# Four-layer gated cross-attention: the third attention laid out as a line of steps beside the last expert outputs

## The edit

Attention 2 gets a function of its own, `a2_step`. Its steps -3 to 2 are called with the expert outputs 10 to 15, so the scores of tiles 0, 1 and 2 stand behind outputs 13, 14 and 15. Tiles 0 to 3 (the first batch) are transposed three steps and projected two steps ahead, with bank 7 for the projection. Tiles 4 to 7 are normalised, transposed and projected within the step before their scores. The addition of the second batch's expert sum to X moves into step 2 of VectorE.

```diff
     def qbank(l, t):
-        return bank[5][:, P:2 * P] if l == 2 and t >= 2 else bank[6][:, 0:P]
+        return bank[7 if l == 2 and t < TPB else 6][:, 0:P]
...
+    def a2_step(eng, kind, i):
+        first, scores, late = 0 <= i + 3 < TPB, 0 <= i < TILES, TPB <= i + 1 < TILES
+        if kind == "pe":
+            if 0 <= i + 2 < TPB:
+                pe_q(eng, 2, i + 2)
+            if first:
+                pe_xT(eng, 2, i + 3)
+            ahead(eng, kind, 2, i)
+            if scores:
+                pe_scores(eng, 2, i, 0)
+            if late:
+                pe_xT(eng, 2, i + 1)
+            if i == 2:
+                eng.wait_ge(S["xupd"], XDONE["f1"])
+            if i >= 2:
+                pe_turn(eng, 2, i - 2, 0)
+            if late:
+                pe_q(eng, 2, i + 1)
+            if i >= 3:
+                pe_pv(eng, 2, i - 3, 0)
+        if kind == "act":
+            if 0 <= i + 2 < TPB:
+                act_q(eng, 2, i + 2)
+            if first:
+                act_xT(eng, 2, i + 3)
+            ahead(eng, kind, 2, i)
+            if late:
+                act_xT(eng, 2, i + 1)
+            if scores:
+                act_exp(eng, 2, i, 0, half=0)
+            if i >= 2:
+                act_pt(eng, 2, i - 2, 0)
+            if late:
+                act_q(eng, 2, i + 1)
+            if scores:
+                act_exp(eng, 2, i, 0, half=1)
         if kind == "dve":
...
+            if i >= 4:
+                dve_xupd(eng, 2, i - 4)
+            if i == 2:
+                dve_f1_done(eng, 1)
+                eng.memset(mr[:, :, :], -1.0)
+            if late:
+                dve_a_apply(eng, 2, i + 1)
+            if TPB <= i + 2 < TILES:
+                dve_a_stats(eng, 2, i + 2)
+            ahead(eng, kind, 2, i)
+            if scores:
+                dve_max(eng, 2, i, 0)
+            if 1 <= i <= TILES:
+                dve_norm(eng, 2, i - 1, 0)
...
             if kind == "dve":
                 if o == 8:
                     dve_f1_done(eng, 0)
+                if 10 <= o < 10 + TPB:
+                    dve_a_apply(eng, 2, o - 10)
                 if o + 2 < 16:
                     dve_f1_out(eng, o + 2)
-            first2(eng, kind, o)
-        if kind == "dve":
-            dve_f1_done(eng, 1)
+                if 8 <= o < 8 + TPB:
+                    dve_a_stats(eng, 2, o - 8)
+            if o >= 10:
+                a2_step(eng, kind, o - 13)
...
-            attention([2], pe, "pe", -1, 1)
+            for i in range(3, TILES + 1):
+                a2_step(pe, "pe", i)
```

More of the change, by code:

```diff
@@ L641, in pe_turn @@
         pe.wait_ge(S["pt_sb"], u + 2)
-        if l == 2:
-            pe.wait_ge(S["q_sb"], min(t + 4, TILES))
+        if l == 2 and t == 0:
+            pe.wait_ge(S["q_sb"], TPB)
         if u == 0:
@@ L755, in pe_q @@
         pe.wait_ge(S["xt_sb"], TILES * l + t + 1)
-        if l == 2 and t >= 2:
+        if l == 2 and t < TPB:
             pe.wait_ge(S["q_sb"], t)
-            pe.wait_ge(S["pt_sb"], UNIT0[2] + 2 + max(t - 4, 0))
         else:
@@ L815, in attention @@
                     pe_scores(eng, *us[i])
-                if layers == [2] and 2 <= i + 2 < TILES:
-                    pe_q(eng, 2, i + 2)
                 if 2 <= i < n + 2:
@@ L826, in attention @@
                     act_pt(eng, *us[i - 2])
-                if layers == [2] and 2 <= i + 2 < TILES:
-                    act_q(eng, 2, i + 2)
                 if 0 <= i < n:
@@ L1131, in build @@
     A1_REST = 3
-    def first2(eng, kind, o):
-        if kind == "dve":
[L1136 to L1146, removed]
+    def a2_step(eng, kind, i):
[34 more added lines that the diff above has]
+                act_exp(eng, 2, i, 0, half=1)
+        if kind == "dve":
+            if i >= 4:
[12 more added lines that the diff above has]
+                dve_norm(eng, 2, i - 1, 0)
+        if kind == "pool":
+            if late:
+                pool_xbias(eng, 2, i + 1)
+            if TPB <= i + 2 < TILES:
+                pool_ln(eng, ln_index(2, i + 2))
+            ahead(eng, kind, 2, i)
@@ L2074, in _ @@
             for o in range(8, 16):
-                first2(pool, "pool", o)
-            attention([2], pool, "pool", -1, 1)
+                if 10 <= o < 10 + TPB:
+                    pool_xbias(pool, 2, o - 10)
+                if 8 <= o < 8 + TPB:
+                    pool_ln(pool, ln_index(2, o - 8))
+                if o >= 10:
+                    a2_step(pool, "pool", o - 13)
+            for i in range(3, TILES + 1):
+                a2_step(pool, "pool", i)
             a2_tail(pool, "pool")
@@ L2095, in _ @@
             f1_second(act, "act")
-            attention([2], act, "act", -1, 1)
+            for i in range(3, TILES + 1):
+                a2_step(act, "act", i)
             a2_tail(act, "act")
@@ L2113, in _ @@
             f1_second(dve, "dve")
-            dve.memset(mr[:, :, :], -1.0)
-            attention([2], dve, "dve", -1, 1)
+            for i in range(3, TILES + 1):
+                a2_step(dve, "dve", i)
             a2_tail(dve, "dve")
```

## The program it belongs to

```python
x = x + tanh(g_xattn[l]) * xattn_l(layernorm(x), ctx)
x = x + tanh(g_ffn[l]) * ffn_l(layernorm(x))
# attention of layer 2: 4 heads of 32
q = x @ Wq.T ; k = kv @ Wk.T ; v = kv @ Wv.T
attn = softmax(q @ k.T / sqrt(32)); out = (attn @ v) @ Wo.T + bo
```

## The kernel as it stood

| what | value |
|---|---|
| median of 3 runs | 494.37 us (492.51 to 494.65) |
| the profiled execution's own time / its span | 493.45 / 491.7 us |
| TensorE / VectorE / ScalarE busy | 95% / 68% / 53% of the span |
| TensorE on the chain of waits | 83% |
| granted TensorE clock, mean | 0.999 |
| one transpose of a normalised tile (L731) | 0.30 us |
| one query projection (L761) | 0.39 us |
| one turn of probabilities (L648, L649) | 0.60 + 0.27 us |

### One profiled run, no edit

How to read it: one execution, slowest core, us unless ns; L and a number is a source line. 1 busy time by engine, 2 the same in 40 slices (tenths; PEclk the granted TensorE clock), 3 DMA queues, 4 the chain that set the end, 5 groups by cost and what they waited for, 6 DMA issues and landing times.

```text
span 491.7 us, 10956 instructions
## 1 busy us (share of the span) xinstructions
PE 467.9 (95%) x3891; PEld 333.7 (68%) x3895; DVE 336.6 (68%) x934; ACT 261.8 (53%) x915; POOL 106.1 (22%) x231
## 2 busy tenths in 40 slices
PE   8999999999999999998999999997999998999976
PEld 4655688888888888886833344785967674666653
DVE  1555878888999888887764443677975556667633
ACT  3444787888877777766700122415865333444431
POOL 1000011111224222320020001034226011244332
PEclk9999999999999999999999999999999999999999
DMA  8910400000000000001354532340000000000000
GB/s 218 320 63 3 171 1 2 1 2 2 2 1 2 1 1 1 3 0 52 108 157 170 162 107 66 98 117 1 1 1 1 1 1 1 4 3 2 3 24 23
DMA packets 12886, 23.35 MB, mean 47 GB/s; under 512 B 2016, under 2 KB 5056, under 8 KB 12448
## 3 DMA queue, kind: packets, MB, share of 16 engines
q1 hardware_dynamic: 12432, 22.33, 14.6%
q10 hardware_dynamic: 400, 0.31, 0.2%
HBM read 22.05 MB, written 0.59 MB: 46 GB/s over the span
## 4 chain that ended last, share of the span: by engine, by line
PE 83%; DVE 8%; ACT 3%; issue 3%; POOL 3%; POOLq 0%; ACTq 0%; DVEq 0%
PE psum L598 14%; PE psum L668 11%; PE psum L648 6%; PE psum L1180 5%; PE psum L1597 3%; PE psum L1183 3%; PE psum L1511 3%; PE psum L669 3%; PE psum L1498 3%; PE psum L286 2%; PE psum L1360 2%; PE psum L309 2%; PE psum L1690 2%; PE psum L1733 2%; PE psum L323 2%
## 5 line engine op out<-in xcount | busy, mean ns | idle before, releaser
L623 ACT ACTIVATE E<-psum,nm 128x154 f32<-128x154 f32 x288 | 110.2, 394 | 49.2 <-DVE nm L613 26.2
L598 PE MATMUL psum<-G,xT 128*128 128x308 f32 x256 | 82.5, 428 | 0.0
L668 PE MATMUL psum<-VOM,PT 128*128 128x128 f32 x576 | 76.4, 275 | 0.5 <-DVE X L687 0.4
L668 PEld LDWEIGHTS psum<-VOM,PT 128*128 128x128 f32 x576 | 70.0, 192 | 1.0 <-DVE X L687 1.0
L623 ACT ACTIVATION_READ_ACCUMULATOR E<-psum,nm 128x1 f32 x288 | 60.1, 209 | 0.0
L635 DVE TENSOR_TENSOR NM<-E,rr 128x512 f32<-128x512 f32 x72 | 50.0, 694 | 2.5
L655 ACT ACTIVATE PT<-psum 128x640 f32<-128x640 f32 x72 | 50.5, 702 | 1.6 <-PE psum L649 1.6
L598 PEld LDWEIGHTS psum<-G,xT 128*128 128x128 f32 x256 | 41.8, 191 | 10.5 <-issue 5.8
L648 PE MATMUL psum<-cf_sb,NM 128*128 128x128 f32 x288 | 43.7, 274 | 3.8 <-ACT PT L655 2.3
L648 PEld LDWEIGHTS psum<-cf_sb,NM 128*128 128x128 f32 x288 | 34.0, 141 | 19.0 <-issue 9.1
L217 POOL TENSOR_SCALAR ve<-mv 128x1 f32<-128x1 f32 x40 | 8.8, 219 | 143.7 <-DVE mv L213 142.9
(11 more groups left out here) (274 smaller groups left out, 903.6 us busy)
## 6 DMA issues: line engine op xcount, KB each, us to landing
VOM<-r_rows SPq DMA_DIRECT2D x32, 256.0 KB, 3.6
VOM<-r_rows SPq DMA_DIRECT2D x32, 128.0 KB, 3.0
w_sb<-in_w SPq DMA_DIRECT2D x1, 2056.0 KB, 7.2
w_sb<-in_w SPq DMA_DIRECT2D x1, 1610.0 KB, 12.3
w_sb<-in_w SPq DMA_DIRECT2D x1, 1024.0 KB, 10.0
w_sb<-in_w SPq DMA_DIRECT2D x5, 192.0 KB, 7.2
w_sb<-in_w SPq DMA_DIRECT2D x3, 256.0 KB, 6.7
X<-in_x SPq DMA_DIRECT2D x1, 512.0 KB, 12.2
```

The lines of the kernel that those rows point to most:

```text
L598: mm = pe.matmul(dst, lhs, G[l % 2][:, t // TPB, h:h + 2, :], start=True, stop=(l != 1))
L623: a = act.activation(E[:, u % 2, j, 0:KEYS], sview(u)[j // 2][:, (j % 2) * KEYS:(j % 2 + 1) * KEYS], ACT.Exp, bias=nm[:, u % 2, j:j + 1], ...
L668: pe.matmul(o, PT[:, u % 2, j, :], VOM[l % 2][:, t // TPB, 4 * g + j, :], start=(g == 0 and j == 0), stop=False)
```

## On the chip

Slower: a run takes 0.61% more time than it did.

The changed kernel takes 497.03 us (median of 6 runs, 496.22 to 497.6) against 493.99 us before (6 runs, 492.51 to 494.65): 3.0 us more, a ratio of 1.0061 with a 95% interval of 1.0047 to 1.0076. The profiled execution has 497.3 us and a span of 495.5 us.

A forecast was written before the change was run, and what follows sets the result against it. The prediction took TensorE to bound the stretch before the change and a ring of waits to pace the second batch after it. Its terms, -1.8 + 2.7 + 0.6 = +1.5 us, gave 495.9 us, range 493.0 to 498.2.

The forecast's parts named there:

- What bounds the stretch: From the first of the last eight expert outputs to tile 3's scores: TensorE bounds, needing 17.3 us before the change.
- The gain ahead of tile 3: Last eight expert outputs to tile 3's scores: at most 3 us can go, 1.8 us gain expected.
- The ring: Second batch: scores, maximum, exponentials, PT, query and next scores wait in turn, about 3.85 us a step with handover.
- VectorE's added work as the rival pace: Second batch's steps: VectorE gets some 0.7 us more per step, at about 3.6 us; no chance of its own given.
- Tile 4: Second batch: its statistics must wait for the batch's update, a further 0.6 us lost.
- The sum: Whole kernel: -1.8 + 2.7 + 0.6 = +1.5 us, passed on unchanged by what follows tile 7.
- the late steps: Four steps, tiles 3 to 7: 15.4 us instead of 12.7, 2.7 us lost, with 0.6 us more for tile 4.

## Looking back

### Why the time went up, and where the prediction was off

The main cause is a ring of waits that the change closes in the second batch, by the order in which ScalarE serves it. The change projects the query of tile i+1 inside step i, and ScalarE copies it behind half of tile i's exponentials and behind PT, the copy of the turned probabilities. The next scores need that copy, so each step from tile 4 to tile 7 is a closed ring (scores, maximum, exponentials, PT, query, next scores) of 3.92 to 4.04 us, where the kernel before went from scores to scores in 2.81 to 3.03 us with TensorE always busy. The three steps take 11.99 us instead of 8.77. With only ScalarE's order changed, so that the copy comes ahead of the exponentials, the kernel took 494.61 us instead of 497.03, and the stretch from the last eight outputs to tile 7's scores was 30.89 us instead of 32.48. With 30.02 us before, that is 1.59 of the 2.46 us that the stretch lost. (The two medians are 2.4 us apart; runs of like mean granted clock are 1.7 to 1.8 us apart.) The 2.46 us are a net sum: the steps from tile 3 to tile 7 lost 4.01 us, and 1.55 us were gained ahead of them. The order on ScalarE is the largest part of the loss that one edit has shown, and 2.43 us of the 4.01 remain when it is mended.

- *What bounds the stretch.* The prediction took TensorE as the bound before the change and expected a ring through three engines after it. From tile 4 to tile 7 the profiles show just that: TensorE without a gap before, then scores, VectorE's maximum, ScalarE's exponentials, PT and query. Ahead of tile 4 TensorE was less of a bound than the prediction had it: before the change it was busy for 14.49 of the 17.31 us to tile 3's scores and for 3.27 of the 3.94 us of the next step.
- *The gain ahead of tile 3.* Forecast 1.8 us, measured 17.31 - 15.76 = 1.55 us. A run with the first three score products behind the outputs shows 1.08 us of it to be the interleaving; the other 0.47 us came without it, most likely because preparation of the late tiles (4 to 7) had left this stretch. The prediction had said that the change removes little arithmetic here and fills gaps. TensorE's idle time fell only from 2.82 to 2.35 us, and its busy time from 14.49 to 13.41 us. The prediction named ScalarE, VectorE and the batch's update as what would keep TensorE from filling its gaps. The update shows, as a wait of 0.61 us ahead of the turn at 340.50; but from 327.66 to 333.88 us the chain of waits of the changed kernel lies on GpSimd, which the prediction did not name. It works out the scale of the normalisation (ve, rstd) of tiles 0 to 3 there and adds a bias to X:

```profile
327.66 0.56 POOL ve L217
...
333.32 0.56 POOL rstd L219
...
334.43 0.33 PE psum L731
```

  No run tried this stretch with less work on GpSimd.
- *The ring.* Forecast 3.85 us a step, summed from the starts of one step of the kernel before. Measured 3.92, 4.04 and 4.03 us. The excess of the later two has a row: the transpose for the feed-forward part stands ahead of the scores on TensorE and waits for the same query's copy, because both use PSUM bank 6. The kernel before had the late tiles' queries in bank 5. Timeline of the changed kernel:

```profile
353.65 0.30 PE L966 MATMUL psum<-cf_sb,xf 128*128 128x128 f32 x1 [0.49 <-ACT qT L777]
...
353.79 1.26 PE L598 MATMUL psum<-G,qT 128*128 128x308 f32 x4
```

  The transpose ends the wait and the scores start 0.14 us behind it. The Trainium skill says, under "TensorE: Matmul & The Clock Gate", section "Step-by-step: what each phase is for", that only weight loads are pulled forward on this engine and that matmuls stay in program order; by that rule the scores cannot pass the transpose, and the trace agrees, with the transpose at 353.65 and the scores at 353.79. Late queries in a bank of their own were not tried.
- *VectorE's added work as the rival pace.* The prediction put it just below the ring. In the changed kernel VectorE was busy for 3.46, 3.51 and 2.99 us of the three steps. With VectorE's instructions and order unchanged and the query copied earlier, two steps fell to 3.18 and 3.30 us, so VectorE did not set the 3.9 to 4.0 us. In the third step of that run, 4.12 us, it did count: the maximum of tile 5 started 0.61 us after its scores had ended, behind the normalisation work that the change had added.
- *Tile 4.* The prediction added 0.6 us because its statistics must wait for the update of the batch; the step from tile 3 to tile 4 took 4.73 us against 3.94 before, 0.8 us more, of which part was already in the ring's sum. The reason it gave does not hold as stated: in the run with the first three score products behind the outputs, where the update stands two steps earlier, this step still took 4.58 us. In both, tile 4 is normalised, transposed and projected within that one step, and the chain of waits runs through the exponentials and PT of tile 2 to ScalarE's copy of tile 4's transposed rows, which stands behind them, and on to the projection. An order with that copy ahead of them was not tried.
- *The sum.* Forecast -1.8 + 2.7 + 0.6 = +1.5 us; the stretch shows -1.55 + 0.79 + 3.22 = +2.46 us and the medians +3.0 us. The direction and the main mechanism, the ring, held, and 497.03 us lies inside the range of 493.0 to 498.2. The chances were placed less well: 0.56 stood on a change within 0.5% and 0.30 on the outcome that came, slower by over 0.5% (a ratio of 1.0061, though its interval of 1.0047 to 1.0076 reaches below 1.005). The mis-sized terms are the late steps: forecast 2.7 + 0.6 = 3.3 us for the four of them, measured 0.79 + 3.22 = 4.01 us. The forecast set the same 15.4 us for all four, as if the step with tile 4 in it were a plain ring step.
- *What opening the ring leaves.* With the query copied first the kernel is still 1.1 us slower than before (494.61 against 493.53 us in those runs). Its four late steps take 4.54, 3.18, 3.30 and 4.12 us, where the kernel before took 3.94, 2.93, 3.03 and 2.81: 2.43 us more. In the second and third TensorE has no idle time and only more to do. In the last, 1.31 us longer, tile 7's transpose waits for the copy of YT, the feed-forward part's transposed input, which uses the same PSUM bank and stands on ScalarE behind four exponentials, and these in turn wait for VectorE's late maximum. How much of it is the bank, the order on ScalarE or VectorE's added work stays open.

### What to carry to other kernels

Before a preparation is moved nearer to its use, list what the copying engine does ahead of it in the same step: if one of those instructions depends on the step's own result, the loop is closed, and where it is longer than the busiest engine's work its length is the new step. The length can be summed ahead of time from the starts of one step in the old trace (3.85 us forecast here, 3.92 to 4.04 measured). Here a changed order within one engine, which opened the ring in two of three steps, gave back more of the stretch (1.59 us) than preparing three tiles a further step ahead (0.59 us). Work that fills a gap elsewhere is only a gain if what it displaces does not land where the engine had none.

### What the runs showed of the hardware

The 1.28 us that the profiled execution of the changed kernel had lost before the change's first instruction is a fall of TensorE's clock. Both kernels have the same order of work there, and in both TensorE had just sat idle for 1.91 us, waiting for the routing weights (RW), in the changed kernel first and then in the kernel before:

```profile
226.90 0.95 PE L1002 MATMUL psum<-cf_sb,RW 128*16 128x128 f32 x4 [1.91 <-DVE RW L1108]
```

```profile
227.30 0.60 PE L1007 MATMUL psum<-cf_sb,RW 128*16 128x128 f32 x4 [1.91 <-DVE RW L1113]
```

The windows of the changed kernel (the granted clock is the third number from the end):

```profile
226.00:228.00 2.00, 1.10 (x5) 0.92 (x6) 1.00 (x5) 1.33 (x6) 0.00 (x0) 0.75 0.00 0
228.00:230.00 2.00, 2.00 (x6) 0.93 (x5) 0.00 (x0) 0.48 (x1) 0.00 (x0) 0.50 0.07 16
```

and of the kernel before:

```profile
228.00:230.00 2.00, 2.00 (x15) 1.60 (x14) 0.76 (x1) 0.53 (x1) 0.00 (x0) 1.00 0.07 16
```

At 0.50 the engine is on the lower of its two levels, 1.2 GHz, and the score products there take 1.24 us a pair where they took 0.69. The changed kernel was 0.39 us ahead before that stretch (222.76 against 223.15 at the turn of the probabilities) and 1.29 us behind after it (231.99 against 230.70 at the next scores), so the fall cost 1.68 us in this execution. The four other variants, in their profiled executions, kept 1.00 from 226 to 232 us. Among all runs, those with a mean granted clock of 0.997 took 496.77 to 497.6 us with the change and 494.46 to 494.82 us without it, about 2.5 us apart, which is what the stretch shows. The two runs with the change at 1.000 took 496.22 and 496.43 us; the 18 without it at 0.999 or 1.000 have a median of 493.5 us, 2.8 us less. So part of the 3.0 us between the medians is the clock. Four of six runs with the change had that mean clock, and of the kernel before four of the 22 for which it was recorded. Why one execution keeps its clock through the same idle time and another does not is open.
